# Fewer small VectorE instructions for the quantisation scales of a 16-batch attention and feed-forward stack

## The chip, the cores and the metric

The kernel runs on one core of one Trainium2 chip. The metric is the device time of one execution in microseconds; the median of several runs is quoted. The engines are TensorE (PE, with its weight loads listed as PEld), VectorE (DVE), ScalarE (ACT), GpSimd (POOL) and SyncE (SP, which only issues DMAs here).

## The reference, cut to what matters

Sixteen batches of 128 tokens by 128 features pass through four residual parts, each on layer-normalised tokens: an autocorrelation attention, a two-layer local attention stack with gated feed-forward, a gated cross attention with a context of 77 rows, and a last feed-forward whose two matrix products work on quantised values. The change is in that last part:

```python
def act_quant(x):
    scale = 127.0 / jnp.clip(jnp.max(jnp.abs(x), axis=-1, keepdims=True), 1e-05)
    return jnp.clip(jnp.round(x * scale), -128, 127) / scale

def weight_quant(w):
    scale = 1.0 / jnp.clip(jnp.mean(jnp.abs(w)), 1e-05)
    return jnp.clip(jnp.round(w * scale), -1, 1) / scale
...
h = bit_linear(x, w1)                       # act_quant(x) @ weight_quant(w1).T, 128 -> 512
h = depthwise_conv1d(h.transpose(0, 2, 1), conv_w, conv_b).transpose(0, 2, 1)
h = jax.nn.silu(h)
return bit_linear(h, w2)                    # act_quant(h) @ weight_quant(w2).T, 512 -> 128
```

Each token has its own activation scale (twice: 128 features before w1, 512 before w2); each weight matrix has one scale.

## The kernel before

The 16 batches are worked in four groups of four (g = 0 to 3). A set-up up to about 60 us finds the delays of the first part and folds weights. Then one hand-written list, `ORDER`, names every step of every group ("hq.3.2" is step hq of group 3 for batch 2), and each engine runs its own share of the steps in the order of that list, as straight-line code. Steps of neighbouring groups are interleaved, so most of the time an engine alternates between the attention of one group and the last part of the group before. Group 3 has nothing behind it: its last part ends the kernel. Groups 0 and 1 take the last part in one chunk of four batches, groups 2 and 3 in two chunks of two (`CHUNKS`).

The order of the steps is kept across engines by semaphores. Results of TensorE lie in eight PSUM banks; a bank is handed on by a "filled" and a "freed" semaphore. Within VectorE an instruction that needs the result of the one before is chained with `fsteps.link` (or `steps`, `psteps`, `hsteps`), which lets the instruction raise a semaphore and makes VectorE wait for it before it goes on:

```python
def link(self, eng, ins):
    self.n += 1
    ins.then_inc(self.sem, 1)
    eng.wait_ge(self.sem, self.n)
```

The last part of a group, in the order of its steps: `z_moments zn zT qc kc s1 s2 p1 p2 c2s a s2c g mix` (cross attention and its gate), `mixT` (residual x3 and its moments), `quant` (VectorE normalises x3 and quantises it for w1, lines 1127 to 1144), `dT` (TensorE turns the quantised tokens, ScalarE copies them out), `hc` (TensorE multiplies by w1, ScalarE writes the centre tap and the bias, VectorE adds the two outer taps, lines 1151 and 1153), `h` (TensorE turns the result, ScalarE applies SiLU into `sil`), `hq` (VectorE quantises the hidden values of one batch into `silb`, lines 1156 to 1166), `hqT` (TensorE turns `silb`, ScalarE copies it out as `silT`), `ffn` (TensorE multiplies by w2; VectorE in `result`, line 1171, multiplies by the scale and adds x3; SyncE stores). There are 6 steps `quant` (one per chunk) and 16 steps `hq` (one per batch).

The scale of a token is a column of a small tensor: `amax` for `quant`, `amax2` for `hq`, both 128 x 4 rows x 4 batches. Before the change row 0 holds the maximum (then the clipped one), row 2 its reciprocal, row 1 127 times that (what values are multiplied by before they are rounded), row 3 the factor that takes rounded values back. `qscale` holds the scales of the two weight matrices, and in column 4 that of w2 divided by 127. Rounding itself is an addition and subtraction of the constant `MAGIC`.

The end of `ORDER` reads:

```
c2s.3.1 a.3.1 s2c.3.0 ffn.2.1 s2c.3.1 g.3.0 mix.3.0 g.3.1 mix.3.1 mixT.3.0 mixT.3.1
quant.3.0 quant.3.1 dT.3.0 hc.3.0.0 dT.3.1 hc.3.1.0 hc.3.0.1 hc.3.0.2 hc.3.0.3
hc.3.1.1 hc.3.1.2 h.3.0 h.3.1 hq.3.0 hc.3.1.3 hqT.3.0 hq.3.1 h.3.2 hqT.3.1 h.3.3
hq.3.2 hqT.3.2 hq.3.3 ffn.3.0 hqT.3.3 ffn.3.1
```

Of the kernel before, what the change touches and what calls it, by code (L numbers as in the profile page):

```python
# [9 lines left out]
ALU = mybir.AluOpType  # L10
# [234 lines left out]
def batches_of(g, c):  # L245

    return range(*CHUNKS[g][c])
# [127 lines left out]
def xattn_ffn_stack_kernel(nc, x, ctx_in, ctxT_in, consts, weights, rows_in, out):  # L375
    stack = ExitStack()
    with stack:
        def sb(name, shape, dt=F32):
            return stack.enter_context(nc.sbuf_tensor(name, shape, dt))

        def sem(name):
            return stack.enter_context(nc.semaphore(name))
# [42 lines left out]
        qscale = sb("qscale", [128, 6])  # L425
# [26 lines left out]
        x3 = sb("x3", [128, NB, 128])  # L452
# [44 lines left out]
        amax2 = sb("amax2", [128, 4, NB])  # L497

        def within(tensor, at, shape, dt=F32):
# [7 lines left out]
            if len(shape) == 2:  # L507
# [95 lines left out]
        centre_ready = Signal(sem("centre_tap_ready"), told("hc"))  # L603
        silq_ready = Signal(sem("quantised_hidden_ready"), told("hq"))
        x3_stored = {a: Signal(sem(f"result_{a}_stored"), [(g, c) for g, (_, c) in told("ffn") if CHUNKS[g][c][0] == a], 16)
                     for a in range(0, NB, 2)}
        steps = Chain(sem("vector_steps"))
        psteps = Chain(sem("next_group_vector_steps"))
        hsteps = Chain(sem("feed_forward_vector_steps"))
        fsteps = Chain(sem("last_part_vector_steps"))  # L610
# [181 lines left out]
        def _(dve):  # L792
# [106 lines left out]
            def tap_weights(g):  # L899

                dve.tensor_scalar(q2T[:, :, :].rearrange("p a o -> p (a o)"), q2, -1.0, None, ALU.max)
                dve.tensor_scalar(qscale[:, 4:5], qscale[:, 1:2], 1.0 / 127.0, None, ALU.mult)
                dve.tensor_scalar(taps[:, :, :].rearrange("p a k -> p (a k)"),
                                  taps[:, :, :].rearrange("p a k -> p (a k)"), qscale[:, 0:1], None,
                                  ALU.mult).then_inc(taps_ready, 1)
                dve.wait_ge(taps_ready, 1)
# [14 lines left out]
            def normalise(g, n, src, dst, mv, rs, rs_ready, batches=range(NB)):  # L921

                rs_ready.wait(dve, g, n)
                for b in batches:
                    last = dve.tensor_scalar(dst[:, b, :], src(b), mv[:, b, 0:1], rs[:, b:b + 1],
                                             ALU.subtract, ALU.mult)
                return last
# [192 lines left out]

            def token_scales(g, am):

                fsteps.link(dve, dve.tensor_scalar(am[:, 0, :], am[:, 0, :], 1e-5, None, ALU.max))
                fsteps.link(dve, dve.reciprocal(am[:, 2, :], am[:, 0, :]))
                dve.tensor_scalar(am[:, 1, :], am[:, 2, :], 127.0, None, ALU.mult)

            def quantised_tokens(g, c):
                a, b = CHUNKS[g][c]
                am = amax[:, :, a:b]
                fsteps.link(dve, normalise(g, ("mixT", c), lambda b: x3[:, b, :], zn, fmeanvar, frstd, frstd_ready,  # L1130
                                           batches_of(g, c)))

                fsteps.link(dve, dve.tensor_reduce(am[:, 0, :], zn[:, a:b, :], AX.X, ALU.max,
                                                     apply_absolute_value=True))
                token_scales(g, am)
                fsteps.link(dve, dve.tensor_scalar(am[:, 3, :], am[:, 0, :], 1.0 / 127.0, None, ALU.mult))
                for b in batches_of(g, c):
                    last = dve.tensor_scalar(yq[:, b, :], zn[:, b, :], amax[:, 1, b:b + 1], MAGIC,
                                             ALU.mult, ALU.add)
                fsteps.link(dve, last)  # L1140
                for b in batches_of(g, c):
                    last = dve.tensor_scalar(yd[:, b, :], yq[:, b, :], MAGIC, amax[:, 3, b:b + 1],
                                             ALU.subtract, ALU.mult)
                yd_ready.raised_by(last)
# [11 lines left out]
            def quantised_hidden(g, b):  # L1156
                am = amax2[:, :, b:b + 1]
                banks.wait_read(dve, g, ("h", b))
                fsteps.link(dve, dve.tensor_reduce(am[:, 0, :], sil[:, b, :], AX.X, ALU.max,
                                                     apply_absolute_value=True))  # L1160
                token_scales(g, am)
                fsteps.link(dve, dve.tensor_scalar(am[:, 3, :], am[:, 0, :], qscale[:, 4:5], None, ALU.mult))
                fsteps.link(dve, dve.tensor_scalar(sil[:, b, :], sil[:, b, :], am[:, 1, :], MAGIC,
                                                     ALU.mult, ALU.add))
                silq_ready.raised_by(dve.tensor_scalar(silb[:, b % 2, :], sil[:, b, :], MAGIC, 127.0,
                                                       ALU.subtract, ALU.min))

            def result(g, c):
                banks.wait_filled(dve, g, ("ffn", c))
                for n, b in enumerate(batches_of(g, c)):  # L1170
                    last = dve.scalar_tensor_tensor(x3[:, b, :], banks.of(g, ("ffn", c))[:, n * 128:n * 128 + 128],
                                                    amax2[:, 3, b:b + 1], x3[:, b, :], ALU.mult, ALU.add)
                banks.frees(g, ("ffn", c), last)

            work = {
# [2 lines left out]
                "z_moments": z_moments, "zn": cross_tokens,  # L1178
                "s1": largest_scores("s1"), "s2": largest_scores("s2"), "p1": probabilities("s1"), "p2": probabilities("s2"),
                "mix": gated_sum, "mixT": mixed, "quant": quantised_tokens, "hc": convolved,  # L1180
                "hq": quantised_hidden, "ffn": result,
                "magnitudes": magnitudes, "rounding": rounded_weights, "taps": tap_weights}

# [482 lines left out]
```

## Time and profile before

| | |
|---|---|
| median of 3 runs | 542.84 us (541.48 to 544.13) |
| profiled execution, its own time | 541.28 us |
| its span, first to last instruction | 539.3 us |
| mean granted TensorE clock | 0.953 of full speed |
| busy: PE / PEld / DVE / ACT / POOL | 473.8 / 354.7 / 457.8 / 377.7 / 280.0 us |

The profile is one execution. The busy times overlap. The chain that ended last is followed back from the last instruction: at each step to what released it, or to the instruction before it on its engine. In lists of instructions a duration is that of one instruction from start to end; two instructions of VectorE in a row can overlap by a little, so the start-to-start distance is what a place in its queue costs. The granted clock is given as a share of TensorE's full 2.4 GHz: 1.00 is that level, 0.50 is 1.2 GHz, and a value between them is a stretch that holds both.

### The profile page before, as it was taken

How to read it: one execution, taken by the hardware profiler on the slowest of the kernel's cores; microseconds unless marked ns; L12 is line 12 of the kernel's file. 1: busy time of each engine (PE TensorE's matmuls, PEld its weight loads, DVE VectorE, ACT ScalarE, POOL GpSimd, SP SyncE). 2: the span in 40 equal slices, each digit the busy share in tenths (PEclk: the TensorE clock that was granted, in tenths of full speed). 3: DMA queues.
4: the chain of work that ended last, by engine and by line, in shares of the span. 5: the costliest groups of instructions: out<-in, count | busy, mean ns of one | idle time of the engine just before them, and what ended most of it. 6: DMA issues, size and time to landing. Idle time of an engine off the chain costs nothing.

```text
span 539.3 us, 10431 instructions
## 1 busy us (share of the span) xinstructions
PE 473.8 (88%) x3388; PEld 354.7 (66%) x3388; DVE 457.8 (85%) x1306; ACT 377.7 (70%) x1069; POOL 280.0 (52%) x252
## 2 busy tenths in 40 slices
PE   1873889899999999999999999999999999987564
PEld 1863446677667778767777676777758679765433
DVE  3584699978899888899888999899999898799776
ACT  0110467788878786787997869997787999566452
POOL 2000488668687785588588344667555563200200
PEclk9995789999999999999999999999999999998875
DMA  8602110000001000000000000000000000000000
GB/s 252 268 0 67 39 33 2 2 0 14 1 1 31 2 1 1 2 14 1 1 1 1 1 2 12 1 1 3 21 13 2 1 1 21 1 2 1 21 0 19
DMA packets 9556, 11.58 MB, mean 21 GB/s; under 512 B 492, under 2 KB 8225, under 8 KB 9377
## 3 DMA queue, kind: packets, MB, share of 16 engines
q1 hardware_dynamic: 9505, 10.93, 6.3%
q8 instruction: 28, 0.46, 0.4%
q14 instruction: 23, 0.19, 0.1%
HBM read 9.86 MB, written 1.06 MB: 20 GB/s over the span
## 4 chain that ended last, share of the span: by engine, by line
PE 63%; DVE 22%; ACT 6%; issue 4%; DMA 2%; POOL 1%; SPq 1%; DVEq 0%; ACTq 0%; POOLq 0%
PE bank L1413 20%; PE bank L1405 12%; PE bank L1422 9%; PE bank L1469 5%; PE bank L1487 5%; PE bank L1518 4%; PE bank L1465 2%; ACT prob L1239 1%; DVE ssq L967 1%; DVE hconv L1153 1%; SPq L619 1%; DMA scales<-in_rows_dram 1%; DVE hconv L1151 1%; DVE t_cos L986 1%; DVE t_sin L989 1%
## 5 line engine op out<-in xcount | busy, mean ns | idle before, releaser
L728 POOL TENSOR_TENSOR rnorm<-ssqc,minus_half 128x8 f32<-128x8 f32 x64 | 105.5, 1653 | 48.5 <-DVE ssqc L972 48.2
L1413 PE MATMUL bank<-late_weights,yT 128*128 128x512 f32 x192 | 100.9, 627 | 2.6 <-ACT prob L1239 1.6
L1239 ACT ACTIVATE prob<-bank,nmax 128x128 f32<-128x128 f32 x256 | 91.3, 388 | 12.5 <-DVE nmax L1000 12.1
L739 POOL TENSOR_TENSOR qk<-t_cos,rnorm 128x512 f32<-128x512 f32 x64 | 67.1, 1049 | 43.2 <-issue 31.0
L749 POOL TENSOR_TENSOR prob<-prob,rinv 128x512 f32<-128x512 f32 x64 | 67.3, 1057 | 32.5 <-DVE rinv L1008 32.5
L1239 ACT ACTIVATION_READ_ACCUMULATOR prob<-bank,nmax 128x1 f32 x256 | 58.2, 227 | 0.0
L1224 ACT ACTIVATE sq<-bank 128x512 f32<-128x512 f32 x64 | 39.2, 620 | 15.6 <-PE bank L1413 15.1
L967 DVE TENSOR_REDUCE ssq<-sq 128x8 f32<-128x512 f32 x64 | 43.2, 675 | 7.2 <-ACT sq L1224 7.2
L1518 PE MATMUL bank<-zT,w1g 128*128 128x256 f32 (+1 forms) x192 | 47.1, 382 | 2.5 <-DVE x L945 0.9
L1000 DVE TENSOR_REDUCE nmax<-bank 128x4 f32<-128x512 f32 x64 | 42.9, 680 | 7.0 <-PE bank L1469 6.8
L994 DVE TENSOR_TENSOR t_cos<-t_cos,t_sin 128x512 f32<-128x512 f32 x64 | 46.7, 729 | 2.2
L1413 PEld LDWEIGHTS bank<-late_weights,yT 128*128 128x128 f32 x192 | 32.7, 198 | 20.9 <-issue 15.9
L1202 ACT ACTIVATE probT<-bank 128x512 f32<-128x512 f32 x64 | 38.4, 616 | 8.1 <-PE bank L1405 7.9
L986 DVE TENSOR_TENSOR t_cos<-bank,rope 128x512 f32<-128x512 f32 x64 | 43.6, 681 | 0.0
L989 DVE TENSOR_TENSOR t_sin<-bank,rope 128x512 f32<-128x512 f32 x64 | 43.5, 680 | 0.0
L1405 PEld LDWEIGHTS bank<-cst,qk 128*128 128x128 f32 x256 | 30.0, 142 | 18.3 <-issue 11.8
L1405 PE MATMUL bank<-cst,qk 128*128 128x128 f32 x256 | 39.0, 278 | 3.4 <-POOL qk L739 2.8
L1469 PEld LDWEIGHTS bank<-kT,qT 64*128 64x128 f32 x512 | 31.1, 187 | 13.5 <-issue 13.5
L1518 PEld LDWEIGHTS bank<-zT,w1g 128*128 128x128 f32 (+1 forms) x192 | 32.1, 178 | 11.5 <-ACT zT L1202 3.5
L1405 PE MATMUL bank<-cst,prob 128*128 128x128 f32 x256 | 37.6, 274 | 0.0
L1469 PE MATMUL bank<-kT,qT 64*128 64x128 f32 x512 | 37.2, 285 | 0.0
L1405 PEld LDWEIGHTS bank<-cst,prob 128*128 128x128 f32 x256 | 29.7, 141 | 11.3 <-issue 9.1
(205 smaller groups left out, 1073.1 us busy)
## 6 DMA issues: line engine op xcount, KB each, us to landing
late_weights<-in_weights_dram SPq DMA_DIRECT2D x1, 2944.0 KB
x<-in_x_dram SPq DMA_DIRECT2D x4, 256.0 KB, 2.8
t_cos<-in_weights_dram SPq DMA_DIRECT2D x1, 682.0 KB, 9.4
prob<-in_ctx_dram SPq DMA_DIRECT2D x1, 616.0 KB
ctxT<-in_ctxT_dram SPq DMA_DIRECT2D x4, 154.0 KB, 3.5
ctxF<-in_ctxT_dram SPq DMA_DIRECT2D x4, 154.0 KB, 2.1
hank<-delay_weights SPq DMA_DIRECT2D x4, 154.0 KB
cst<-in_constants_dram SPq DMA_DIRECT2D x1, 576.5 KB, 6.9
```

The costliest lines, as they stand in the source:

```text
L728: rnorm_ready.raised_by(pool.tensor_tensor(rnorm[:, p, heads], ssqc[:, p, heads], minus_half[:, 0:HEADS], ALU.pow))
L739: qk_ready.raised_by(pool.tensor_tensor(qk[:, p, part, :].rearrange("p (h d) -> p h d", h=HEADS), t_cos[:, p, part, :].rearrange("p (h d) ...
L749: prob_ready.raised_by(pool.tensor_tensor(prob[:, p, s, :, :], prob[:, p, s, :, :], rinv[:, p, HALF * s:HALF * s + HALF].unsqueeze(2).to_b ...
L967: steps.link(dve, dve.tensor_reduce(ssq[:, p, heads], sq[:, p, part, :].rearrange("p (h d) -> p h d", h=HEADS), AX.X, ALU.add))
L986: dve.tensor_tensor(t_cos[:, p, part, :].rearrange("p (h d) -> p h d", d=DH), u[:, :].rearrange("p (h d) -> p h d", d=DH), cos, ALU.mult)
L989: ins = dve.tensor_tensor(t_sin[:, p, part, :].rearrange("p (h c d) -> p h c d", c=2, d=DH // 2), u[:, :].rearrange("p (h c d) -> p h c d" ...
L1239: ins = act.activation(prob[:, p, s, h, :], banks.of(g, ("sim", i, s))[:, h * 128:h * 128 + 128], ACT.Exp, bias=nmax[:, p, HALF * s + h:HA ...
L1405: ins = pe.transpose(u[0:rows, n * width:(n + 1) * width], part, (ident if idn is None else idn)[0:width, 0:width])
L1413: ins = pe.matmul(bk.of(g, name)[0:rows, 0:cols], lhsT, rhs, start=(n == 0), stop=(n == len(pairs) - 1))
L1422: ins = pe.matmul(bk.of(g, name)[0:rows, m * width:(m + 1) * width], lhsT, rhs, start=(n == 0), stop=(n == len(pairs) - 1))
L1469: ins = pe.matmul(banks.of(g, name)[:, h * 128:h * 128 + 128], qT[64 * s:64 * s + 64, p, h, :], kT[64 * s:64 * s + 64, p, h, :], start=Fal ...
L1518: ins = pe.matmul(banks.of(g, name)[0:HT[j], 256 * n:256 * n + 256], w1g[:, l, at:at + HT[j]], tokens, start=True, stop=True)
```

## The change

The clipping of the maximum and a division by 127 become one instruction, which gives the factor back (row 3) directly; its reciprocal is the factor forth (row 1). So a step `quant` issues two small instructions between its maximum and its first rounding where it issued four. A step `hq` issues two where it issued four, and one new one behind the rounding: the factor back times the weight scale, into row 2, which `result` reads. That new one carries a `link`. `qscale` column 4 and the instruction that fills it (line 902) go.

```diff
             def tap_weights(g):
 
                 dve.tensor_scalar(q2T[:, :, :].rearrange("p a o -> p (a o)"), q2, -1.0, None, ALU.max)
-                dve.tensor_scalar(qscale[:, 4:5], qscale[:, 1:2], 1.0 / 127.0, None, ALU.mult)
...
             def token_scales(g, am):
 
-                fsteps.link(dve, dve.tensor_scalar(am[:, 0, :], am[:, 0, :], 1e-5, None, ALU.max))
-                fsteps.link(dve, dve.reciprocal(am[:, 2, :], am[:, 0, :]))
-                dve.tensor_scalar(am[:, 1, :], am[:, 2, :], 127.0, None, ALU.mult)
+                fsteps.link(dve, dve.tensor_scalar(am[:, 3, :], am[:, 0, :], 1e-5, 1.0 / 127.0, ALU.max, ALU.mult))
+                fsteps.link(dve, dve.reciprocal(am[:, 1, :], am[:, 3, :]))
...
                 token_scales(g, am)
-                fsteps.link(dve, dve.tensor_scalar(am[:, 3, :], am[:, 0, :], 1.0 / 127.0, None, ALU.mult))
                 for b in batches_of(g, c):
...
                 token_scales(g, am)
-                fsteps.link(dve, dve.tensor_scalar(am[:, 3, :], am[:, 0, :], qscale[:, 4:5], None, ALU.mult))
                 fsteps.link(dve, dve.tensor_scalar(sil[:, b, :], sil[:, b, :], am[:, 1, :], MAGIC,
                                                      ALU.mult, ALU.add))
                 silq_ready.raised_by(dve.tensor_scalar(silb[:, b % 2, :], sil[:, b, :], MAGIC, 127.0,
                                                        ALU.subtract, ALU.min))
+                fsteps.link(dve, dve.tensor_scalar(am[:, 2, :], am[:, 3, :], qscale[:, 1:2], None, ALU.mult))
...
                     last = dve.scalar_tensor_tensor(x3[:, b, :], banks.of(g, ("ffn", c))[:, n * 128:n * 128 + 128],
-                                                    amax2[:, 3, b:b + 1], x3[:, b, :], ALU.mult, ALU.add)
+                                                    amax2[:, 2, b:b + 1], x3[:, b, :], ALU.mult, ALU.add)
```

## Rows read from the trace of the kernel before

**Rows 1.** The page: busy time by engine, and the chain's shares by engine

```profile
PE 473.8 (88%) x3388; PEld 354.7 (66%) x3388; DVE 457.8 (85%) x1306; ACT 377.7 (70%) x1069; POOL 280.0 (52%) x252
...
PE 63%; DVE 22%; ACT 6%; issue 4%; DMA 2%; POOL 1%; SPq 1%; DVEq 0%; ACTq 0%; POOLq 0%
```

**Rows 2.** Stages: length, PE, PEld, DVE, ACT, POOL busy, clock, DMA share, GB/s

```profile
320.00:465.00 145.00, 140.37 (x1119) 107.97 (x1118) 130.97 (x373) 126.95 (x367) 81.59 (x74) 1.00 0.03 7
465.00:486.00 21.00, 18.16 (x110) 14.57 (x109) 19.91 (x75) 13.07 (x27) 2.65 (x4) 1.00 0.00 1
486.00:500.00 14.00, 10.15 (x70) 8.20 (x69) 12.61 (x47) 9.51 (x24) 0.69 (x1) 0.88 0.00 1
500.00:515.00 15.00, 8.07 (x50) 5.91 (x50) 11.21 (x48) 4.93 (x12) 2.87 (x4) 0.80 0.06 19
515.00:537.00 22.00, 12.65 (x65) 8.99 (x64) 16.99 (x50) 10.40 (x18) 0.00 (x0) 0.66 0.02 6
```

**Rows 3.** The chain that ended last, in order of time: start, us, what

```profile
117.43 1.75 PE bank L1413 x10
...
303.02 0.18 DVE amax L1123
...
491.77 1.86 PE bank L1405 x10
...
532.27 0.17 DVE amax L1123
...
533.97 0.61 PE bank L1405 x4
```

**Rows 4.** VectorE in order of time, step quant.3.1: start, us, instruction

```profile
513.63 0.17 DVE L1123 TENSOR_SCALAR amax<-amax 128x2 f32<-128x2 f32 x1
513.83 0.17 DVE L1124 RECIPROCAL amax<-amax 128x2 f32<-128x2 f32 x1
514.03 0.17 DVE L1125 TENSOR_SCALAR amax<-amax 128x2 f32<-128x2 f32 x1
...
514.31 0.48 DVE L1138 TENSOR_SCALAR gated<-zn,amax 128x128 f32<-128x128 f32 x2
```

**Rows 5.** VectorE in order of time, step hq.3.3 and what follows it

```profile
532.27 0.15 DVE L1123 TENSOR_SCALAR amax<-amax 128x1 f32<-128x1 f32 x1
532.46 0.16 DVE L1124 RECIPROCAL amax<-amax 128x1 f32<-128x1 f32 x1
532.66 0.15 DVE L1125 TENSOR_SCALAR amax<-amax 128x1 f32<-128x1 f32 x1
532.73 0.20 DVE L1162 TENSOR_SCALAR amax<-amax,qscale 128x1 f32<-128x1 f32 x1
532.97 0.49 DVE L1163 TENSOR_SCALAR gated<-gated,amax 128x512 f32<-128x512 f32 x1
533.49 0.43 DVE L1165 TENSOR_SCALAR silb<-gated 128x512 bf16<-128x512 f32 x1
533.83 0.60 DVE L1171 SCALAR_TENSOR_TENSOR x<-bank,amax,x 128x128 f32<-128x128 f32 x2
```

**Rows 6.** Groups of VectorE instructions, shapes apart: busy us, mean ns, idle before

```profile
L896 DVE TENSOR_SCALAR gated<-gated 128x512 f32<-128x512 f32 x2 | 0.9, 428 | 0.1
...
L897 DVE TENSOR_SCALAR q1T<-gated 128x512 f32<-128x512 f32 x1 | 0.4, 427 | 0.0
```

**Rows 7.** Two lines' instructions: shortest, median, longest ns, first and last start

```profile
L918 DVE TENSOR_SCALAR fvareps<-fmeanvar x12: 169/170/864, 245.2 to 509.8; 128x2 f32<-128x2 f32 x8, 128x4 f32<-128x4 f32 x4
...
L1162 DVE TENSOR_SCALAR amax<-amax,qscale x16: 203/205/206, 326.1 to 532.7; 128x1 f32<-128x1 f32 x16
```

**Rows 8.** VectorE in order of time, after step hq.2.2: idle time in brackets

```profile
494.43 0.32 DVE L1077 TENSOR_REDUCE nm<-bank 128x2 f32<-128x154 f32 x1 [0.45 <-PE bank L1422]
```

**Rows 9.** Two shorter stretches, columns as in the stages above

```profile
492.00:495.00 3.00, 3.00 (x16) 2.81 (x14) 2.38 (x9) 2.34 (x4) 0.00 (x0) 0.50 0.00 0
...
500.00:506.00 6.00, 5.35 (x42) 4.72 (x42) 2.88 (x11) 4.20 (x11) 1.45 (x2) 1.00 0.16 46
```

## The prediction

> **What bounds the kernel now.** The page comes first. TensorE and VectorE are busy about equally long, and the chain that ended last runs 63% on TensorE and 22% on VectorE [rows 1]. So a microsecond taken from VectorE is worth something only where the chain lies on VectorE, and the next view has to say where. By stages, TensorE is busy for 140.37 of the 145 us from 320 to 465, VectorE for 130.97; from 465 us on VectorE leads in every stage, POOL falls almost silent (0.69 us of 14, 2.87 of 15, 0 of 22) and the granted clock sinks to a mean of 0.66 [rows 2]. Group 3 has no successor to fill TensorE, so the end is a VectorE chain with short visits to TensorE and ScalarE.
>
> Then the chain itself, read for the lines of the change. The clipping of line 1123 is executed 22 times, 6 times in quant and 16 times in hq. Twelve of these lie on the chain: quant.0.0 at 303.02 us (the first), quant.2.0, quant.2.1, quant.3.0, quant.3.1, and seven hq (2.0, 2.1, 2.3, 3.0 to 3.3), the last at 532.27 us [rows 3]. The ten others stand in stretches where the chain is on TensorE, or, as hq.2.2, where VectorE arrives early: it then idles 0.45 us for TensorE [rows 8].
>
> **What a small instruction costs.** VectorE's instructions in order of time give start-to-start distances, and these differ by what stands behind the instruction. With a link behind it, a small one takes 0.19 to 0.20 us (line 1123 to 1124, 1124 to 1125) and line 1162, which also reads a scale per partition, 0.24 us. Without a link, line 1125 is followed after only 0.07 us [rows 5]. In quant the distances are 0.20, 0.20, and 0.28 us for lines 1125 and 1136 together [rows 4]. The removed instructions are thus one linked and one nearly free one each.
>
> **Quant.** Before: from the clipping to the first rounding 514.31 - 513.63 = 0.68 us. After: clipping with division and the reciprocal, 0.20 + 0.20 = 0.40 us [rows 4]. That is 0.28 us less per step. The second arithmetic operation in the clipping I cost at nothing: over 512 elements two immediates take 428 ns and one 427 [rows 6]; one nanosecond more is the bound above, nothing the one below.
>
> **Hq.** From the clipping to the multiplication of line 1163: 532.97 - 532.27 = 0.70 us before, 0.19 + 0.20 = 0.39 after, so `silb` is ready 0.31 us earlier [rows 5]. What is moved behind the rounding has a price. Today the next VectorE instruction starts 533.83 - 533.49 = 0.34 us after line 1165. The new instruction takes that place, and as it carries a link, the next one waits for its end. It has the form of line 1162 (one column, one scale per partition, a link), so I take 0.24 us [rows 5]. No trace of before shows a small instruction directly behind a 512-element one; below it is bounded by 0.07 us, above by 0.86, the longest of line 918, a two-column instruction whose median is 170 ns. Line 1162 itself never left 203 to 206 ns [rows 7]. I take the row of its own form. Queued behind it are VectorE's next step (the outer taps, another hq, a maximum of scores), and TensorE waits for those, but not for the new instruction: only `result` reads it, in order on the same engine. Its cover, where VectorE then waits for something anyway, hides it; where there is none, an hq gains VectorE 0.31 - 0.24 = 0.07 us and no more.
>
> **The sum along the chain.** quant.0.0: it releases TensorE, and 160 us of mostly TensorE follow [rows 2], where each other input would have to come earlier too. Bounds 0 and 0.28 us; I take 0, as VectorE and POOL feed that stretch at the same rate as before. quant.2.0 and quant.2.1: 2 x 0.28 = 0.56, with VectorE busy 19.91 of 21 us there [rows 2]. hq.2.0: 0.07; hq.2.1: 0.31, because there the chain leaves through `silb` to TensorE at 491.77 us [rows 3], and the new instruction runs beside TensorE; hq.2.2 nothing (0.45 us of idle behind it [rows 8]); hq.2.3: 0.07. quant.3.0 and quant.3.1: 0.56. hq.3.0, 3.1, 3.2: 3 x 0.07 = 0.21. hq.3.3: 0.31, since its `silb` releases TensorE at 533.97 us [rows 3] and the last `result` waits for TensorE. Sum: 0.56 + 0.45 + 0.56 + 0.52 = 2.09 us, with quant.0.0 at most 2.37.
>
> Line 902 goes from the step taps: an unlinked one-column instruction, 0.07 us by its like [rows 5], while the chain is on TensorE (a run of ten products at 117.43 us [rows 3]). Worth nothing; without that cover 0.07 us.
>
> The Trainium skill has a rule that weighs these instructions otherwise. "VectorE: DVE Perf Modes", section "The DRAIN you can't avoid", says that the next instruction does not start before the pipe is empty and that a semaphore costs nothing extra; its section "Rules for kernel authors" draws from it that the number of operations counts, not that of semaphores. Here an unlinked neighbour starts 0.07 us later and a linked one 0.19 [rows 5], so the trace does not bear it out; the sum by that rule is the third rival below.
>
> From the profiled execution's own time, 541.28 us, the sum gives 539.2 us. That execution lies 1.56 us under the median of the runs, so on the median's scale it is 542.84 - 2.1 = **540.7 us**, 0.39% less. Its own range, with quant.0.0 in or out and the new instruction between 0.15 and 0.30 us in the five places where it counts, is 540.0 to 541.1 us. About 0.5% (2.7 us) is what a measurement can tell from no change, as the three runs lie 2.65 us apart.
>
> **The rivals.**
>
> 1. *The clock stays up at 491.9 us.* TensorE idles for `silb` of hq.2.1, starts at 491.77 [rows 3], and from 492 to 495 us works through at 0.50 of full speed [rows 9]. Now the two idle times for `silb` before that stretch shorten, together by 0.38 us, and it may keep the full clock. For: TensorE idles less ahead of the fall. Against: by little. Worth: the products there take half as long, but VectorE, which waits for them, is only 0.45 us behind [rows 8], so 0.45 us at most: 540.2 us.
>
> 2. *What is won is waited away again.* TensorE's queue holds steps of two groups in a fixed order; if behind quant.2.1 and quant.3.1 another input is late next (the attention stack's last down projection; ScalarE's copy of the turned tokens), quant brings nothing, and with hq.2.x gone the same way hq.3.x alone stays, 0.52 us: 542.3 us. For: TensorE has 18.16 us of work in the 21 us after 465 [rows 2]. Against: from 500 us VectorE leads by over 3 us in each stage [rows 2].
>
> 3. *Each instruction has the same price, linked or not.* With 0.19 us for each, quant wins 2 x 0.19 = 0.38, hq 0.19 on VectorE (four become three) and 0.38 to `silb`. Along the chain, quant.0.0 left out: 4 x 0.38 + 5 x 0.19 + 2 x 0.38 = 3.2 us, 539.6 us, faster by 0.6%. Against it: the 0.07 us [rows 5]. This is the rule of the Trainium skill's page named above.
>
> 4. *Slower: the clock comes back late.* From 500 to 506 us the clock is 1.00 and TensorE busy 5.35 us [rows 9], nearly all on the chain (weighted sums, gate). It is at 0.50 from 492 to 495 us and back by 500, with TensorE at work without a pause in the first of these stretches. If the shifted start keeps it low until 506 us, that work takes up to 5.35 us more: 540.7 + 5.4 = 546.1 us. It decides against the change (over 545.5 us) only if nine tenths of that stretch fall to the low clock. For: the mean clocks of the last stages show that it does fall there. Against: in this stretch TensorE is dense.
>
> That the change doesn't do what it says, because the new instruction costs VectorE more than the 0.31 us saved, would need stretching as in line 918's longest case; line 1162, which has its form, shows none in 16 executions [rows 7], so I give it no case of its own.
>
> **How the numbers follow.** Forecast 0.57, rival 1 0.12, rival 2 0.17, rival 3 0.06, rival 4 0.06, the rest (slower, from a cause not seen) 0.02. The forecast lies 0.6 us from the bound of faster, and medians of three wander by about 1 us, so 0.17 of its 0.57 goes to faster; so do 0.05 of rival 1 and all of rival 3: 0.28. Slower: rival 4 and the rest, 0.08. Same: 0.64. The range leaves out rival 4 and runs from rival 3 less 1 us to rival 2 plus 0.9: 538.6 to 543.2 us.
>
> **What will show it.** Right: line 1123's successor at 154 ns; the first rounding of quant 0.40 us after it, line 1163's successor 0.39 us after it; the new instruction 0.34 us behind the start of `silb`'s, and what follows it 0.24 us later; TensorE's start for hqT.2.1 0.9 us, for dT.3.1 1.6 us and for hqT.3.3 2.1 us earlier. Wrong: an instruction between 0.3 and 0.9 us behind the rounding; TensorE's starts behind quant.2.1 or for dT.3.1 unmoved; a clock of 1.00 at 493 us or of 0.50 at 502 us.

## The result, and the profile after

The changed kernel took 538.86 us in the median of 7 runs (538.10 to 541.99), the kernel before 541.48 us in 7 runs, the three of the section on the time before among them: a ratio of 0.9944 with a 95% interval of 0.9923 to 0.9966. By the ratio it is faster by 0.56%, some 3.0 us; the medians lie 2.6 us apart. The forecast was 2.1 us (0.39%), with a time that cannot be told from no change as the likeliest outcome. The interval ends short of 1, so the gain is there, but it holds the forecast's 0.39%: that the forecast was too small is read from the traces below, not from the times. The time lies in the forecast range, near its lower end, also because the forecast of 540.7 us was reckoned from the first three runs, whose median of 542.84 us lies 1.4 us above that of all seven. The profiled execution took 538.57 us, its span is 536.3 us; before it was 541.28 and 539.3.

The page's busy line and chain line of the changed kernel, to be held against [rows 1]:

```profile
PE 471.5 (88%) x3363; PEld 354.6 (66%) x3388; DVE 455.7 (85%) x1277; ACT 378.7 (71%) x1069; POOL 280.2 (52%) x252
...
PE 60%; DVE 21%; ACT 10%; issue 4%; DMA 2%; POOL 1%; SPq 1%; DVEq 0%; ACTq 0%; POOLq 0%
```

VectorE is 29 instructions and 2.1 us of busy time poorer, but the span is 3.0 us shorter. Busy time does not say what a chained instruction costs, since the wait behind it is not counted as busy.

The single steps came out as worked out. VectorE in quant.3.1 and in hq.3.3 of the changed kernel, in order of time (start, us, instruction), against [rows 4] and [rows 5]:

```profile
511.44 0.17 DVE L1122 TENSOR_SCALAR amax<-amax 128x2 f32<-128x2 f32 x1
511.65 0.17 DVE L1123 RECIPROCAL amax<-amax 128x2 f32<-128x2 f32 x1
511.85 0.48 DVE L1135 TENSOR_SCALAR gated<-zn,amax 128x128 f32<-128x128 f32 x2
...
529.63 0.15 DVE L1122 TENSOR_SCALAR amax<-amax 128x1 f32<-128x1 f32 x1
529.82 0.16 DVE L1123 RECIPROCAL amax<-amax 128x1 f32<-128x1 f32 x1
530.01 0.48 DVE L1159 TENSOR_SCALAR gated<-gated,amax 128x512 f32<-128x512 f32 x1
530.53 0.43 DVE L1161 TENSOR_SCALAR silb<-gated 128x512 bf16<-128x512 f32 x1
530.88 0.21 DVE L1163 TENSOR_SCALAR amax<-amax,qscale 128x1 f32<-128x1 f32 x1
531.12 0.61 DVE L1168 SCALAR_TENSOR_TENSOR x<-bank,amax,x 128x128 f32<-128x128 f32 x2
```

From the clipping to the first rounding of quant: 0.41 us where it was 0.68. In hq: 0.38 us to the multiplication (0.70 before), and behind the rounding the new instruction starts 0.35 us after the one that writes `silb`, with the next one 0.24 us later. Its 16 executions lie within 4 ns:

```profile
L1163 DVE TENSOR_SCALAR amax<-amax,qscale x16: 205/208/209, 326.4 to 530.9; 128x1 f32<-128x1 f32 x16
```

**Where the time came from.** Instructions that occur equally often in both kernels can be paired, and the difference of their starts shows where the gain arises. Two pairs around quant.0.0 and quant.1.0, from the kernel before (first fence) and the changed one:

```profile
283.53 0.68 DVE L967 TENSOR_REDUCE ssq<-sq 128x8 f32<-128x512 f32 x1
...
392.50 0.68 DVE L967 TENSOR_REDUCE ssq<-sq 128x8 f32<-128x512 f32 x1
```

```profile
283.33 0.68 DVE L966 TENSOR_REDUCE ssq<-sq 128x8 f32<-128x512 f32 x1
...
391.79 0.68 DVE L966 TENSOR_REDUCE ssq<-sq 128x8 f32<-128x512 f32 x1
```

At 283 us, before any instruction of the change has mattered, this execution is 0.20 us ahead. That is the start of the execution, not the change: in the executions below it lies anywhere from -0.2 to +1.4 us. At 392 us it is 0.71 us ahead, and 0.51 of that was won in the stretch that the forecast gave nothing. The table holds such shifts against the kernel before, in us, for all executions of this study; what the change does is the difference between two lines of a column.

| start in the kernel before | changed | changed, again | quant alone | hq alone | in result | in result, again | beside reciprocal | slow quant | slow hq |
|---|---|---|---|---|---|---|---|---|---|
| 283.53, ahead of the change | -0.20 | +1.37 | +0.77 | +0.54 | +0.33 | -0.23 | +0.88 | +0.26 | +0.61 |
| 305.81, behind quant.0.0 | -0.48 | +1.10 | +0.50 | +0.55 | +0.06 | -0.50 | +0.62 | +1.49 | +0.61 |
| 381.30, ahead of quant.1.0 | -0.43 | +1.09 | +0.50 | +0.57 | +0.36 | -0.23 | +0.65 | +1.52 | +1.16 |
| 392.50, behind quant.1.0 | -0.71 | +0.81 | +0.22 | +0.56 | +0.08 | -0.51 | +0.36 | +2.74 | +1.15 |
| 467.61, maximum in quant.2.0 | -0.70 | +0.89 | +0.21 | +0.57 | +0.12 | -0.48 | +0.36 | +2.74 | +1.41 |
| 486.56, behind quant.2.1, ahead of hq.2.0 | -1.26 | +0.34 | -0.33 | +0.56 | -0.43 | -1.03 | -0.18 | +2.73 | +1.41 |
| 510.49, behind hq.2.3, maximum in quant.3.0 | -1.91 | +0.13 | -0.53 | -0.22 | -1.77 | -1.79 | -0.71 | +3.82 | +2.41 |
| 523.83, behind quant.3.1, ahead of hq.3.0 | -2.46 | -0.12 | -1.09 | +0.43 | -1.87 | -2.34 | -1.27 | +4.06 | +2.61 |
| 533.49, rounding of hq.3.3 | -2.96 | -0.60 | -1.09 | -0.05 | -2.80 | -3.27 | -1.83 | +4.06 | +2.62 |

In the first column the quant steps win 0.28, 0.28, 0.56 and 0.55 us; all six arrive, less 0.05 between 305 and 381 us. The stretch with hq.2.0 to hq.2.3 gives 0.65 and the four last hq 0.50. From 283 us on that is 2.76 us.

### The profile page after: what moved, and what is told of

Read it like the earlier page. It is cut to its first block, busy times and chain, and to the rows that moved or that the text cites. A ratio compares the mean times of both kernels' runs of the same rounds, so it can differ in the third digit from the quotient of the medians.

```text
span 536.3 us, 10393 instructions
## 1 busy us (share of the span) xinstructions
PE 471.5 (88%) x3363; PEld 354.6 (66%) x3388; DVE 455.7 (85%) x1277; ACT 378.7 (71%) x1069; POOL 280.2 (52%) x252
## 4 chain that ended last, share of the span: by engine, by line
PE 60%; DVE 21%; ACT 10%; issue 4%; DMA 2%; POOL 1%; SPq 1%; DVEq 0%; ACTq 0%; POOLq 0%
PE bank L1410 19%; PE bank L1402 11%; PE bank L1419 9%; PE bank L1466 5%; PE bank L1484 5%; PE bank L1515 4%; ACT prob L1236 3%; PE bank L1462 2%; DVE hconv L1150 1%; SPq L619 1%; DVE ssq L966 1%; DMA scales<-in_rows_dram 1%; DVE hconv L1148 1%; ACT sq L1221 1%; PE bank L1502 1%
## 5 line engine op out<-in xcount | busy, mean ns | idle before, releaser
L1410 PE MATMUL bank<-late_weights,yT 128*128 128x512 f32 x192 | 98.6, 613 | 2.0 <-ACT prob L1236 1.0
L1410 PEld LDWEIGHTS bank<-late_weights,yT 128*128 128x128 f32 x192 | 31.4, 192 | 19.8 <-issue 16.1
```

Of the source, the lines that this page charges most:

```text
L1410: ins = pe.matmul(bk.of(g, name)[0:rows, 0:cols], lhsT, rhs, start=(n == 0), stop=(n == len(pairs) - 1))
```

## The experiments

Theory A: each quant step is worth its 0.28 us wherever it stands; an hq is worth 0.07 us on VectorE's chain and 0.31 where `silb` releases TensorE, because the new linked instruction costs VectorE 0.24. Theory B, the forecast: the quant steps of groups 0 and 1 bring nothing. Theory C, its third rival: linked and unlinked instructions cost the same. Where the clock falls is a fourth question.

**quant alone.** The kernel before, with the new scales in quant only:

```diff
 def quantised_tokens(g, c):
-                token_scales(g, am)
-                fsteps.link(dve, dve.tensor_scalar(am[:, 3, :], am[:, 0, :], 1.0 / 127.0, None, ALU.mult))
+                two_scales(g, am)          # clip with 1/127 (link), reciprocal (link)
```

> Only the six quant steps get the two-instruction scales; hq stays as before. Theory A (each quant step is worth 0.28 us wherever the chain, or a wait that the chain hides, runs through VectorE): all six count, 6 x 0.28 = 1.7 us less, about 0.3%. Theory B (the forecast's terms: quant.0.0 and quant.1.0 are waited away in the TensorE stretch, the rest of the gain comes from hq and the clock): 4 x 0.28 = 1.1 us less. Read in the trace as the shift of VectorE's instructions against before: by A another 0.28 us earlier behind each of the six steps, by B nothing behind the first two.

Measured: 540.27 us (12 runs) against 542.63 (23 runs), ratio 0.9957 (0.9941 to 0.9974), 2.3 us less with 1.4 to 3.2 in the interval. The shifts give 0.27 us behind quant.0.0, 0.28 behind quant.1.0, 0.54 behind the two of group 2 and 0.56 behind those of group 3: 1.65 us for six steps, as A says. B would have 1.1.

**hq alone.** The changed kernel, with quant as before:

```diff
 def quantised_tokens(g, c):
-                token_scales(g, am)
+                four_scales(g, am)         # clip (link), reciprocal (link), times 127
+                fsteps.link(dve, dve.tensor_scalar(am[:, 3, :], am[:, 0, :], 1.0 / 127.0, None, ALU.mult))
```

> Only the sixteen hq steps get the new scales with the multiplication behind the rounding; quant stays as before. Theory A: 0.07 us at each hq on VectorE's chain and 0.31 where silb releases TensorE, 0.97 us in all, 1.2 us if the clock falls later at 491 us as it did in the changed kernel; about 0.2%. Theory C (linked and unlinked instructions cost the same, 0.19 us): 1.7 us, with 0.19 us per hq in the last stage.

Measured: 540.86 us (12 runs), ratio 0.9965 (0.9950 to 0.9980), 1.9 us less (1.1 to 2.7). The eight hq of groups 0 and 1 move nothing (+0.54 us at 283, +0.56 at 486). hq.3.0 to hq.3.3 give 0.48 us, where A has 0.52 and C would have 0.95. Between them the clock speaks: the stretch from 486 to 510 us wins 0.78 instead of 0.45, the next loses 0.65 though nothing in it is changed. So the trace of this one execution shows only 0.6 us less, and the runs 1.1 to 2.7. A's 0.97 lies just under that interval and C's 1.7 within it, so the times do not decide for A; what speaks against C is the step itself, by the 0.48 us of the last four hq.

**The multiplication in the result step.** The changed kernel with the new instruction taken out of hq:

```diff
 def quantised_hidden(g, b):
-                fsteps.link(dve, dve.tensor_scalar(am[:, 2, :], am[:, 3, :], qscale[:, 1:2], None, ALU.mult))
 def result(g, c):
+                a, b = CHUNKS[g][c]
+                fsteps.link(dve, dve.tensor_scalar(amax2[:, 2, a:b], amax2[:, 3, a:b], qscale[:, 1:2], None, ALU.mult))
                 banks.wait_filled(dve, g, ("ffn", c))
```

> The changed kernel with the multiplication by the weight scale taken out of hq and done once per chunk in the result step, in front of its wait for TensorE. If the new instruction costs VectorE 0.24 us at each hq on the chain (theory A), the hq steps of the last stage are 0.31 us shorter than before instead of 0.07: 5 x 0.24 = 1.2 us less than the changed kernel, 0.8% less than before. If its price is hidden (theory C), nothing changes against the changed kernel. Rival: the six instructions in the result steps cost as much where VectorE does not wait for TensorE there.

Measured: 538.60 us (6 runs), ratio 0.9917 (0.9893 to 0.9940). The last four hq take 0.93 us less than before instead of 0.50. Not the 1.2 that three times 0.31 and one more would be, because ScalarE is late for the last one; VectorE in hq.3.3 of this kernel waits 0.22 us, and its maximum starts 0.64 us after `silb` of hq.3.2 where it was 0.34 before:

```profile
529.06 0.69 DVE L1156 TENSOR_REDUCE amax<-gated 128x1 f32<-128x512 f32 x1 [0.22 <-ACT gated L1314]
...
531.03 0.22 DVE L1166 TENSOR_SCALAR amax<-amax,qscale 128x2 f32<-128x2 f32 x1
531.29 0.61 DVE L1169 SCALAR_TENSOR_TENSOR x<-bank,amax,x 128x128 f32<-128x128 f32 x2
531.82 0.22 DVE L1166 TENSOR_SCALAR amax<-amax,qscale 128x2 f32<-128x2 f32 x1
533.64 0.61 DVE L1169 SCALAR_TENSOR_TENSOR x<-bank,amax,x 128x128 f32<-128x128 f32 x2 [1.60 <-PE bank L1420]
```

And the result step of group 0, where VectorE waits for nothing, pays for the instruction: between 305 and 381 us of the table 0.30 us are lost (0.27 in the second execution below), in the changed kernel 0.05. The shift rises by 0.27 us at the result step itself.

**The multiplication beside the reciprocal, unlinked:**

```diff
 def token_scales(g, am, am2=None):
                 fsteps.link(dve, dve.tensor_scalar(am[:, 3, :], am[:, 0, :], 1e-5, 1.0 / 127.0, ALU.max, ALU.mult))
+                if am2 is not None:
+                    dve.tensor_scalar(am2, am[:, 3, :], qscale[:, 1:2], None, ALU.mult)
                 fsteps.link(dve, dve.reciprocal(am[:, 1, :], am[:, 3, :]))
```

> The changed kernel with the multiplication by the weight scale moved up without a link, between clipping and reciprocal. If an unlinked instruction costs 0.07 us and a linked one 0.19 to 0.24 (theory A): hq is 0.24 us shorter than before for VectorE and silb comes 0.24 us earlier than before: 0.17 us better than the changed kernel at five hq, 0.07 us worse at the two where silb releases TensorE, so 0.7 us less than the changed kernel. If linked and unlinked cost the same (theory C): silb 0.19 us later than in the changed kernel, no gain on VectorE, 0.3 to 0.4 us slower than the changed kernel.

Measured: 538.93 us (6 runs), ratio 0.9928 (0.9906 to 0.9950). VectorE in hq.3.3:

```profile
530.63 0.15 DVE L1122 TENSOR_SCALAR amax<-amax 128x1 f32<-128x1 f32 x1
530.82 0.21 DVE L1124 TENSOR_SCALAR amax<-amax,qscale 128x1 f32<-128x1 f32 x1
530.95 0.15 DVE L1125 RECIPROCAL amax<-amax 128x1 f32<-128x1 f32 x1
531.14 0.48 DVE L1161 TENSOR_SCALAR gated<-gated,amax 128x512 f32<-128x512 f32 x1
```

The unlinked instruction is followed after 0.13 us, not 0.07 as line 1125 before: it reads a scale per partition, the other a constant. Linked behind the rounding the same operation costs 0.24. So hq wins 0.19 us on VectorE and for `silb` (0.70 to 0.51); the last four together 0.56 us against 0.50 in the changed kernel. Four times 0.19 would be 0.76: here too hq.3.3 is held up by ScalarE, and its maximum starts 0.52 us after `silb` of hq.3.2 instead of 0.34. C, by which this kernel should lose 0.3 to 0.4 us against the changed one, is not what is seen; A's gain of 0.7 us is not shown either (0.9928 against 0.9944 and, below, 0.9933), partly because of the 0.13 and partly because of that wait.

**More clippings in quant.0.0 and quant.1.0.** The step of the forecast in doubt, by the kernel before with a load added:

```diff
-                fsteps.link(dve, dve.tensor_scalar(am[:, 0, :], am[:, 0, :], 1e-5, None, ALU.max))
+                for _ in range(1 + more):      # more = 6 in quant of groups 0 and 1, else 0
+                    fsteps.link(dve, dve.tensor_scalar(am[:, 0, :], am[:, 0, :], 1e-5, None, ALU.max))
```

> The kernel before with six more clippings (each with a link, the value unchanged) in quant.0.0 and in quant.1.0 only, 1.2 us of VectorE each by the 0.20 us of a linked instruction. This is the step of the forecast that is in doubt: it let quant.0.0 count for nothing and quant.1.0 stand off the chain. If that is right, little of it reaches the end, under 0.5 us. Theory A (TensorE waits for the quantised tokens of group 0, and behind quant.1.0 for VectorE in a wait that the chain lists as issue): both arrive in full, 2.4 us later behind 395 us and at the end, 0.45% slower.

Measured: 545.76 us (10 runs) against 542.33 (24 runs), ratio 1.0059 (1.0035 to 1.0084), 1.9 to 4.6 us more. The shifts rise by 1.23 us behind quant.0.0 and by 1.22 behind quant.1.0 and are undiminished at 486 us. B is wrong. (The 1.1 us that come on top from 486 to 510 us are the clock's, below.)

**More clippings in hq of groups 0 and 1.** The same loop, more = 3 in those eight steps:

> The kernel before with three more linked clippings in each of the eight hq steps of groups 0 and 1, 0.57 us each, 4.6 us of VectorE in all. These hq stand off the chain. Theory A (what an hq of these groups costs VectorE is waited away in VectorE's own idle times of that stretch, as in the changed kernel's trace, where their 0.06 us each is gone again after some steps): at 465 us less than 1.5 us later. Rival (every delay on VectorE from 300 us on reaches the end): 4.6 us, 0.8% slower.

Measured: 543.93 us (10 runs), ratio 1.0026 (1.0004 to 1.0048), 0.2 to 2.6 us more. Of 4.6 us added, 0.80 us is left at 467 us: +0.55 behind the four hq of group 0, +0.25 behind those of group 1. (The 1.00 us that come on top from 486 to 510 us lie again where the edit changes nothing.) So in the same stretch hq is mostly waited away and quant is not.

**The two kernels once more.**

> The kernel with the multiplication in the result step once more, beside the changed kernel on the same chip: 0.2 to 0.3% less than the changed kernel (1.2 us), if the price of the linked instruction behind the rounding is real; the same if not. In the trace: whether the clock stretches at 491 and 513 to 520 us lie as in its first execution.

> The changed kernel once more: 0.4 to 0.6% less than before. If the late return of the clock at 513 to 520 us is a matter of the execution and not of the kernel, this execution may show another shift there than the first one, by some 0.5 us, while the shifts behind each quant and hq step are those of the first to 0.02 us.

Measured, on one chip: in result 538.48 us (6 runs), 0.9922 (0.9897 to 0.9948); changed 539.42 us (7 runs), 0.9933 (0.9908 to 0.9957). The intervals overlap, so the gain of "in result" over the changed kernel, 0.9 us in the medians, is likely but not shown by the times; the shorter hq is shown by the trace. The shifts behind the quant steps of groups 0 to 2 repeat to 0.02 us, and so does that of the last four hq (0.50 and 0.48 us for the changed kernel, 0.93 twice for the other). The stretches between them do not: the changed kernel wins 0.65 us from 486 to 510 us in its first execution and 0.21 in its second, and 0.55 and 0.25 from 510 to 523 us, the stretch of quant.3.0 and quant.3.1. The expectation that every step repeats to 0.02 us thus failed for these two. "In result" shows the same spread: from 486 to 510 us 1.34 us in its first execution and 0.76 in its second, then 0.10 and 0.55. Its clock did not lie as in its first execution: there it did not fall near 491 us at all, in the second it did:

```profile
486.00:500.00 14.00, 9.76 (x80) 8.08 (x80) 12.75 (x42) 10.22 (x26) 0.70 (x1) 1.00 0.00 0
```

```profile
490.00:493.00 3.00, 2.88 (x15) 2.89 (x16) 2.07 (x7) 1.96 (x4) 0.00 (x0) 0.50 0.00 0
```

## Why the forecast was too small

**The steps whose cost was read from rows hold.** 0.28 us per quant step, 0.31 to `silb`, 0.24 for the new instruction, nothing for the second operation in the clipping (154 ns for one column before and after): all as measured above. quant.2.0 to quant.3.1 brought 1.11 us in the first execution where 1.12 was forecast, hq.3.0 to hq.3.3 0.50 (0.48 in the second execution) where 0.52 was. In the second execution quant.3.0 and quant.3.1 brought 0.25 of their 0.56; the reason is below, with the clock.

**The step that failed: "quant.0.0 ... I take 0", and quant.1.0 among "the ten others [that] stand in stretches where the chain is on TensorE".** Both came to 0.26 to 0.28 us, in each of the six executions that have the edit. With them the sum is 2.65 us instead of 2.09, 0.49% and thus at the bound of faster. The mechanism was known for quant.0.0 and argued away, "as VectorE and POOL feed that stretch at the same rate as before": TensorE idles for its result, and since TensorE is what bounds the next 160 us, every later product starts earlier by what that idle time shrinks. TensorE before and after, at that place:

```profile
305.55 0.66 PE L1405 MATMUL bank<-cst,gated 128*128 128x128 f32 x4 [0.67 <-DVE gated L1142]
```

```profile
305.08 0.66 PE L1402 MATMUL bank<-cst,gated 128*128 128x128 f32 x4 [0.39 <-DVE gated L1139]
```

The idle time goes from 0.67 to 0.39 us. The worry that "each other input would have to come earlier too" weighed little: of 0.28 us 0.23 is left at 381 us (0.27 in quant alone).

For quant.1.0 the row was there and was not read. The chain of the kernel before, around 395 us, and the same of the changed kernel:

```profile
393.29 2.61 PE bank L1413 x12
395.90 0.30 issue
396.20 0.70 PE bank L1505 x4
```

```profile
392.84 2.61 PE bank L1410 x12
395.45 0.04 issue
395.49 0.70 PE bank L1502 x4
```

The chain looks like TensorE throughout, with a short "issue" in it, time for which the profile names nothing that was waited for. In fact line 1505 (step hs.2.0) waits there for the `y` of step wo, which VectorE writes in its own order some steps behind quant.1.0:

```profile
395.81 0.28 DVE L1017 TENSOR_TENSOR y<-bank,y 128x128 f32<-128x128 f32 x1
```

```profile
395.11 0.28 DVE L1016 TENSOR_TENSOR y<-bank,y 128x128 f32<-128x128 f32 x1
```

That instruction ends at 396.09 us before, and TensorE starts at 396.20. In the changed kernel (second line) it ends at 395.39 us and TensorE starts at 395.49; the 0.30 us of "issue" have become 0.04. The profile does not name VectorE here, but the code makes TensorE wait for it, and in all ten executions TensorE starts 0.10 to 0.11 us after this instruction's end. The load of 1.2 us was still there in full at 486 us; it also opened a second wait, as TensorE then idled 1.02 us for the quantised tokens of group 1.

The forecast had named starts of TensorE as signs. They bear out what failed: hqT.2.1 came 1.64 us earlier (490.13), dT.3.1 2.46 (512.90) and hqT.3.3 2.95 (531.02), where 0.9, 1.6 and 2.1 were forecast. Each is 0.7 to 0.9 us more, and 0.71 of that stood already behind quant.1.0: 0.20 from the start, 0.51 from the two steps.

Why hq differs: its reader in that stretch is the turn of `silb`, for which TensorE has other products in front (the first `silb` of group 0 is done at 327.31 us and read at 329.98, without idle time before it), and VectorE itself idles between, as in the 1.21 us that it waits for TensorE at 342.34 us, behind which the shift of the hq steps in "in result" is gone. Of the load of 0.57 us per hq, a sixth was left.

**Rivals 1 and 4, the clock.** Neither came true in the changed kernel, whose clock fell near 491 us and was back by 494 (near 493 and by 497 in its second execution). But the executions together show that the clock moves. The granted clock, in stretches of the changed kernel, of hq alone and of slow quant (columns as in [rows 2]):

```profile
486.00:490.00 4.00, 1.46 (x11) 0.80 (x9) 3.71 (x13) 1.99 (x4) 0.17 (x1) 1.00 0.00 0
490.00:491.00 1.00, 0.87 (x8) 0.87 (x9) 0.93 (x4) 0.44 (x1) 0.00 (x0) 0.78 0.00 0
491.00:493.00 2.00, 2.00 (x10) 1.85 (x9) 1.76 (x7) 1.87 (x4) 0.00 (x0) 0.50 0.00 0
493.00:495.00 2.00, 2.00 (x14) 1.69 (x13) 1.81 (x6) 1.99 (x6) 0.00 (x0) 0.75 0.02 4
```

```profile
486.00:500.00 14.00, 9.26 (x73) 7.00 (x70) 13.02 (x47) 10.19 (x26) 0.70 (x1) 1.00 0.00 1
```

```profile
494.00:500.00 6.00, 5.51 (x26) 4.89 (x27) 4.95 (x16) 4.58 (x9) 0.00 (x0) 0.50 0.00 0
500.00:501.00 1.00, 1.00 (x8) 1.00 (x7) 0.42 (x1) 0.17 (x2) 0.00 (x0) 0.61 0.00 0
```

The fall that lay at 492 us before [rows 9] falls a little later against the work in the changed kernel (TensorE had started hqT.2.1 at 490.13 us, and the first products still got 2.4 GHz); in hq alone it is missing; in slow quant the clock stays at 1.2 GHz for over 6 us. By the table the stretch from 486 to 510 us varies with that: quant alone and slow quant change no instruction in it, and it is 0.20 us shorter in one and 1.09 longer in the other. That the fall is a matter of the execution and not only of the kernel is shown by "in result", which has it in one execution and not in the other, and by the changed kernel, whose two executions lie 0.44 us apart in this stretch and 0.30 in the next.

A missing fall gave 0.33 us in hq alone (0.78 where the edits have 0.45) and 0.58 between the two executions of "in result", so the size of rival 1, 0.45 us, was about right. What rival 4 needed, a clock at 1.2 GHz until 506 us, no run has, and its price of 5.35 us stays untested: in slow quant the clock was back between 500 and 501 us, ahead of the weighted sums of group 3, which in that execution begin some 4 us later, and the stretch cost 1.1 us.

A later rise of the clock, the one near 519 us before, goes with the places where the stretch of quant.3.0 and quant.3.1 fell short. VectorE's maximum of hq.3.0 in the changed kernel's second execution, in the first of "in result" and in hq alone:

```profile
523.71 0.69 DVE L1156 TENSOR_REDUCE amax<-gated 128x1 f32<-128x512 f32 x1 [0.23 <-ACT gated L1313]
```

```profile
521.96 0.69 DVE L1156 TENSOR_REDUCE amax<-gated 128x1 f32<-128x512 f32 x1 [0.36 <-ACT gated L1314]
```

```profile
524.26 0.69 DVE L1163 TENSOR_REDUCE amax<-gated 128x1 f32<-128x512 f32 x1 [0.57 <-ACT gated L1320]
```

These three are 0.31, 0.46 and 0.65 us short of their edits from 510 to 523 us. Measured against the work (the shift at 510 us taken off), their clock rose 1.3, 1.6 and 2.6 us later than before. Slow quant and slow hq, 1.7 and 1.6 us later, lose 0.24 and 0.20. The four others, at most 0.65 us later, have no such wait and lose nothing. How a late rise delays ScalarE there is argued, not shown: TensorE makes that input, and four of its small products take 0.61 us at 1.2 GHz (hqT.3.3) and 0.40 at 2.4 (hqT.2.1).

**Rival 2** (waited away) did not happen behind quant.0.0 to quant.2.1 in any execution. Behind quant.3.0 and quant.3.1 it did in part in the changed kernel's second execution, with the late rise of the clock. **Rival 3**, the rule of the Trainium skill ("VectorE: DVE Perf Modes", section "The DRAIN you can't avoid", that a semaphore costs nothing extra, measured there on eight copies in a row), does not hold for these small instructions: the same multiplication costs 0.24 us with a link and 0.13 without. By its time alone, 539.6 us and 0.6%, rival 3 came nearer to the result than the forecast. That was luck: its 0.38 us per quant step and 0.19 per hq are not what the steps show (0.28 per quant step, and 0.50 us for the last four hq together where it has 0.95).

**What stays open.** The medians say 2.6 us (first comparison) and 2.9 (second), with 1.8 to 4.2 us and 2.3 to 5.0 in the intervals of the ratios; the two traces say 2.76 and 1.97 us from 283 us on. The second trace lies below its interval; it is one execution of 540.63 us where the median is 539.42. How the clock's stretches spread over many executions was not measured, so the last half microsecond has no owner. Nothing was tried that holds the clock up.

## What to carry to other kernels

A gain on an engine that is not the bound can arrive in full where the bound engine idles for that engine's result even once behind it, as long as no other input is late next; so look for the idle times of the bound engine (0.67 us here, and a 0.30 us "issue" in the chain that was another engine's wait), not for the share of the chain that bears the other engine's name. Count what a small instruction costs by start-to-start distances and by whether the engine waits behind it: removing an unlinked neighbour gives a third of what removing a linked one does. And an instruction moved out of a path costs its full linked price where it lands: put it where the engine waits anyway, or unlinked beside another.

## What the runs showed of the hardware

Pairs of instructions in two executions shift against each other by amounts that stay constant to some hundredths of a microsecond from one changed step to the next (+0.50 at 306 and at 381 us in quant alone), so a trace tells gains of 0.3 us that the times, with intervals of over 2 us, cannot. What breaks this is the start of an execution (1.6 us between the earliest and the latest of ten) and the granted clock where TensorE has pauses (from 486 to 510 us, 0.78 us shorter in hq alone and 1.09 longer in slow quant, of which the edits explain 0.45). One instruction of one column costs VectorE 0.07 us in its queue with a constant and no wait behind it, 0.13 with a scale per partition, and 0.19 to 0.24 with a wait.
